# Layer 0's three copies on ScalarE, one place later in a three-layer interaction kernel

## The diff under test

In every layer-1 place but the first, ScalarE no longer makes the two factor halves and the direct half at the place's end. It makes them in the place behind it, after that place's first high parts (`s_highs(n, 0)`) and the high parts of the group in SBUF (`p_highs`), and before its second high parts (`s_highs(n, 1)`). The waits in front of the copies are the same, and so are the copies. The other engines' programs are unchanged.

```diff
+            def next_factor(n):
+
+                s = ORDER[n][1] + 1
+                act.wait_ge(s_l0, s + 1)
+                act.wait_ge(s_pu, g_pu(n, 2))
+                dup(1, s)
+                direct(0, s)
+
...
                 p_highs(n, 0)
                 p_highs(n, 1)
                 load_next(n, 1)
+                if n >= 2 and ORDER[n - 1][0] == 1 and ORDER[n - 1][1] + 1 < STEPS:
+                    next_factor(n - 1)
                 if l == 1 and FIRST_POOL0 <= s + 1 < STEPS:
                     tail_high(s + 1)
                 s_highs(n, 1)
...
-                if l == 1 and s + 1 < STEPS:
-                    act.wait_ge(s_l0, s + 2)
-                    act.wait_ge(s_pu, g_pu(n, 2))
-                    dup(1, s + 1)
-                    direct(0, s + 1)
+                if n == 0:
+                    next_factor(n)
```

## The program it belongs to

```python
e = stack([tbl_f[ids[:, f]] for f in range(39)], axis=1)        # 1024 x 39 x 16
x0 = xk = e
for idx, (W, b) in enumerate([(w0, b0), (w1, b1), (w2, b2)]):   # W: 39 x fk x 128
    z = relu(einsum('bhd,bkd,hks->bsd', x0, xk, W) + b[None, :, None])
    if idx != 2:
        xk = z[:, :64, :]            # the next layer's factor
        direct.append(z[:, 64:, :])
    else:
        direct.append(z)
z = sum(concatenate(direct, axis=1), axis=-1)                   # 1024 x 256
h = concatenate([z, dense_ctx], axis=1)
y = relu(relu(h @ W_top1 + b_top1) @ W_top2 + b_top2) @ W_top3
```

## Where the time went without the edit

| | before |
|---|---|
| time, median of 3 runs (lowest to highest) | 1304.46 us (1304.05 to 1306.1) |
| the profiled execution's own time | 1303.04 us |
| its span in the trace | 1301.2 us |
| granted TensorE clock, mean of the span | 0.986 |
| TensorE (PE) busy | 1177.2 us, 90% |
| VectorE (DVE) busy | 1093.0 us, 84% |
| GpSimd (POOL) busy | 883.0 us, 68% |
| ScalarE (ACT) busy | 561.2 us, 43% |
| TensorE busy between 600 and 900 us | 297.39 us |
| VectorE busy between 600 and 900 us | 276.60 us |
| ScalarE busy between 600 and 900 us | 141.14 us |
| DMA engines' mean share between 600 and 900 us | 0.88 |

### Profiler output for the unedited kernel

The page is one execution under the profiler, slowest core; times in us unless marked ns, Lnnn a source line. Parts: engine busy times, 40 slices in busy tenths (PEclk is TensorE's granted clock), DMA queues, the critical chain, the costliest instruction groups (busy, mean ns, idle before and its releaser), DMA issues.

```text
span 1301.2 us, 11792 instructions
## 1 busy us (share of the span) xinstructions
PE 1177.2 (90%) x3800; PEld 719.1 (55%) x3800; DVE 1093.0 (84%) x689; ACT 561.2 (43%) x607; POOL 883.0 (68%) x560
## 2 busy tenths in 40 slices
PE   0044999999999999999999999999999999999978
PEld 0022555666566666556665666666565656666546
DVE  2046899989999999999999999999999999999972
ACT  0020544445444444444454444444444544444434
POOL 6766577888777777778887877777785554453210
PEclk9987999999999999999999999999999999999989
DMA  5399999899899888888988988888889888885210
GB/s 116 52 223 231 215 246 246 218 242 238 214 240 229 217 244 215 212 227 243 235 210 221 265 222 217 222 221 236 218 218 242 235 207 237 225 212 144 58 44 1
DMA packets 205838, 265.39 MB, mean 204 GB/s; under 512 B 71458, under 2 KB 83810, under 8 KB 204947
## 3 DMA queue, kind: packets, MB, share of 16 engines
q1 hardware_dynamic: 152048, 187.32, 54.5%
q10 hardware_dynamic: 43744, 74.74, 23.9%
q0 software_dynamic: 9984, 2.58, 2.0%
HBM read 261.83 MB, written 9.51 MB: 209 GB/s over the span
## 4 chain that ended last, share of the span: by engine, by line
DVE 54%; issue 22%; PE 10%; POOL 7%; ACT 4%; ACTq 1%; DVEq 0%; DMA 0%; POOLq 0%
DVE s_low L836 21%; DVE prod L826 18%; DVE prod_ps L812 12%; POOL emb L436 6%; PE z_ps L544 3%; ACT s_high L653 3%; PE z_ps L491 2%; DVE logits L848 1%; DVE logits L843 1%; ACTq L277 1%; ACT direct L682 1%; PE z_ps L520 1%; PE z_ps L509 1%; PE z_ps L592 1%; PE z_ps L593 1%
## 5 line engine op out<-in xcount | busy, mean ns | idle before, releaser
L461 POOL TENSOR_TENSOR plow<-prod,p_high 128x1024 fp32r<-128x1024 f32 x128 | 307.0, 2404 | 255.9 <-ACT p_high L662 254.9
L544 PE MATMUL z_ps<-prod,w 128*128 128x512 f32 x1024 | 462.3, 594 | 0.0
L826 DVE TENSOR_TENSOR prod<-x_pair,x_dup 128x2048 f32<-128x2048 f32 x192 | 437.7, 2280 | 4.0 <-DMA x_pair<-x_scratch 4.0
L653 ACT CAST s_high<-prod_ps 128x1536 fp32r<-128x1536 f32 (+1 forms) x192 | 249.6, 1300 | 356.4 <-DVE prod_ps L812 351.6
L436 POOL DMA_INDIRECT emb<-tbl,ids_all x312 | 303.5, 973 | 109.1 <-issue 102.0
L836 DVE TENSOR_TENSOR s_low<-prod_ps,s_high 128x1536 fp32r<-128x1536 f32 (+1 forms) x192 | 302.1, 1574 | 68.5 <-ACT s_high L653 68.5
L812 DVE TENSOR_TENSOR prod_ps<-x_pair,x_dup 128x1536 f32<-128x1536 f32 (+1 forms) x192 | 304.2, 1584 | 27.3 <-ACT x_dup L676 10.5
L544 PEld LDWEIGHTS z_ps<-prod,w 128*128 128x128 f32 x1024 | 194.9, 190 | 195.8 <-issue 185.2
L491 PE MATMUL z_ps<-x_shift,w 128*128 128x512 f32 x372 | 173.6, 605 | 78.9 <-DVE x_shift L855 76.8
L509 PE MATMUL z_ps<-s_high,w_hi 128*128 128x512 f32 x512 | 228.0, 445 | 11.6 <-ACT direct L687 5.9
L445 POOL TENSOR_TENSOR x_shift<-x_shift,x_rep 128x1536 f32<-128x1536 f32 x58 | 201.0, 3469 | 0.4
(11 more groups left out here) (80 smaller groups left out, 601.3 us busy)
## 6 DMA issues: line engine op xcount, KB each, us to landing
x_pair<-x_scratch SPq DMA_DIRECT2D x96, 512.0 KB, 7.1
x_shift<-x_scratch SPq DMA_DIRECT2D x60, 768.0 KB
x_pair<-x_scratch ACTq DMA_DIRECT2D x180, 256.0 KB, 5.6
x_pair<-x_scratch SPq DMA_DIRECT2D x64, 384.0 KB, 5.1
x_pair<-x_scratch ACTq DMA_DIRECT2D x120, 192.0 KB, 5.8
x_rep<-x_scratch SPq DMA_DIRECT2D x186, 78.0 KB
x_pair<-x_scratch SPq DMA_DIRECT2D x44, 256.0 KB, 7.0
tail_a<-x_scratch SPq DMA_DIRECT2D x93, 64.0 KB
```

Source lines behind the costliest of these rows:

```text
L461: nc.gpsimd.tensor_tensor(plow[:, at:at + 2, :], prod[:, at:at + 2, :], p_high[:, 2 * j:2 * j + 2, :].bitcast(FP32), ALU.subtract).then_in ...
L544: last = nc.tensor.matmul(z_ps[l][:, :], w_32[:, plain_at(l, t), :], prod[:, U_SLOT[k] + t - a, :], start=False, stop=False)
L653: nc.scalar.copy(s_high[:, g % 2, 0:b - a, :], prod_ps[:, 0:b - a, :]).then_inc(s_hs, 1)
L826: nc.vector.tensor_tensor(prod[:, at:at + b - a, :], x0_pair[:, s % 2, a:b, :], x_in(l, s)[:, :].unsqueeze(1).to_broadcast([S, b - a, N]), ...
```

## Expected

The prediction took TensorE to bound the kernel: about 30 pairs times 0.48 us is 14 us, and 1304.5 - 14.4 = 1290 us, with 1285 to 1297 us in 8 of 10 cases.

## Timing with the edit

The kernel now needs 1.6% less time.

The changed kernel takes 1284.41 us (median of 4 runs, 1282.94 to 1285.13); the kernel before took 1304.26 us beside it (4 runs). The ratio is 0.9844, with a 95% interval of 0.9827 to 0.9861: it is faster, by 19.9 us. The two profiled executions (1303.04 and 1285.13 us) stand 17.9 us apart, and so do their spans (1301.2 and 1283.3 us).

The account below looks back on a forecast made before the run.

Parts of the forecast that it names:

- What sets the pair: Steady part, 250 to 1,200 us: TensorE bounds the pair repeated every 35.75 us, though VectorE looks just as full.
- What caused the gain: Next place's first cast: starting near 651.6 instead of 654.57 lets VectorE on some 2.3 us earlier, little reaching the end.
- What the copies delay: Second high parts: 2.0 us of copies precede their cast; its low parts end near 661.4, before TensorE asks at 663.1.
- the feared growth of TensorE's wait, to 1319 us: Second high parts: copies hold them up, TensorE's wait grows half a microsecond, 15 us more in all; chance of slower 0.04.
- 30 pairs times 0.48 us is 14 us: Second group's low parts on TensorE: 0.48 us lost once a pair would go, 14.4 us off 1304.5.
- has under 1% to give: TensorE between 600 and 900 us: busy 297.39 of 300 us, so under 1% could be gained.

## Afterwards

### Why the prediction was right in its mechanism and too small in its size

The prediction was 1290 us, 14.4 us less than before; measured were 1284.41 us, 19.9 us less, and 0.6 us below the stated range of 1285 to 1297. A place is one layer (1 or 2) of one step; a pair is a layer-1 place and the layer-2 place behind it, and it repeats through the steady part. The high parts are what ScalarE's cast rounds off a product, the low parts what VectorE or GpSimd has left after subtracting them.

**What sets the pair: right.** The prediction said that TensorE bounds the repeating pair of places and that VectorE only looks as full. With the copies behind the first cast, TensorE runs 299.99 of 300 us and the pair falls only from 35.75 to 35.14 us, though VectorE's idle time of 2.38 us for the first high parts went altogether. With only the direct half's copy moved (0.68 of 2.04 us), VectorE still idled 1.77 us a pair, and the kernel took 1285.63 us against 1303.55.

**What caused the gain: right, and shown.** ScalarE made three copies of layer 0's result, 2.04 us, between layer 0's last matmul and the cast of the next place's first high parts. That made the way from that matmul over ScalarE and VectorE back to TensorE's matmul on the second group's low parts 11.89 us, where TensorE has 11.40 us of other work. Moving the copies alone, with ScalarE still waiting 6.4 us in each pair for layer 0's last matmul, took 1284.05 us, as fast as the full change. One more copy of 0.68 us in that way made each pair 0.69 us longer and the kernel 1324.01 us.

**What the copies delay: right that nothing comes late, and the close times are partly chance.** Counted from the start of layer 0's last matmul, the prediction put the end of the second group's cast 7.8 us after it (659.5 - 651.69) and the end of its low parts 9.7 us after it; the trace has 7.81 (650.45 + 1.45 - 644.09) and 9.67 (652.00 + 1.76 - 644.09), and TensorE asks at 11.40. So the feared growth of TensorE's wait, to 1319 us, did not come: neither that cast nor those low parts are late for TensorE. But the prediction had the copies end 6.2 us after that matmul (657.9 - 651.69) and the cast follow at once. In the trace they end at 5.33 us (649.42 - 644.09), since the first cast began 0.84 us ahead of that matmul and not beside it, and the second cast then waits 1.02 us for TensorE to free its buffer, a wait that the prediction did not have at this point. The two errors nearly cancel.

**The step that failed: "30 pairs times 0.48 us is 14 us", taken as the whole of what TensorE loses.** The term had the right place and the wrong size: a pair shrank by 0.61 us, from 35.75 to 35.14. The 0.48 us is how late the first matmul on the low parts begins, and the engine loses more after it. The next matmul on them begins 0.34 us later instead of 0.23, so a pair costs 0.48 + 0.11, about 0.6 us. The prediction also said that TensorE "has under 1% to give", by its busy time of 297.39 of 300 us. Its own 0.48 us in 35.75 is 1.3% already, and 1.7% was measured: "busy" hid a part of the wait. The rows of before show it in the three matmuls together. Timeline of the kernel before, TensorE:

```profile
627.83 0.96 PE L520 MATMUL z_ps<-s_low,w_hi 128*128 128x512 f32 x3 [0.33 <-DVE s_low L836]
```

They take 0.96 us there, and 0.84 in the kernel after. The surest reading would have been TensorE's own work in a whole pair without its gaps, and not a single gap.

**What was left out: the last layer-1 place.** The prediction counted it at most as one of its 30 pairs, at 0.48 us; it brought 1.5. Layer 0 is over there, so TensorE has less to do, and VectorE's lateness costs it more. Timeline of the kernel before, TensorE, in the last layer-1 place:

```profile
1213.26 0.39 PE L529 MATMUL z_ps<-p_high,w_lo 128*128 128x512 f32 x1
1214.15 0.50 PE L509 MATMUL z_ps<-s_high,w_hi 128*128 128x512 f32 x1 [0.51 <-ACT s_high L653]
...
1215.42 0.39 PE L511 MATMUL z_ps<-s_high,w_lo 128*128 128x512 f32 x1
1216.48 0.96 PE L520 MATMUL z_ps<-s_low,w_hi 128*128 128x512 f32 x3 [0.67 <-DVE s_low L836]
```

and of the kernel after:

```profile
1196.07 0.39 PE L529 MATMUL z_ps<-p_high,w_lo 128*128 128x512 f32 x1
1196.30 0.39 PE L509 MATMUL z_ps<-s_high,w_hi 128*128 128x512 f32 x1
...
1197.43 0.39 PE L511 MATMUL z_ps<-s_high,w_lo 128*128 128x512 f32 x1
1197.82 0.96 PE L520 MATMUL z_ps<-s_low,w_hi 128*128 128x512 f32 x3
```

The first of the two gaps falls from 0.89 to 0.23 us, the second from 1.06 to 0.39: with the slower restart that is 1.5 us in this place. Here VectorE's lead is worth something, and moving only the direct half's copy does not bring it: that kernel's trace has the same two gaps at 0.78 and 1.06 us, which is most of the 1.6 us by which it is slower than the kernel in which all three copies moved and the waits stayed (1285.63 against 1284.05).

**The sum of the two profiled executions.** Each stretch ends at the first high-part matmul of the same place in both traces:

| stretch of the kernel before | before, us | after, us | less |
|---|---|---|---|
| start to 177.59 (fourth place) | 177.59 | 176.79 | 0.80 |
| 28 pairs, to 1178.57 | 1000.98 | 985.27 | 15.71 |
| last places, to 1248.92 | 70.35 | 68.20 | 2.15 |
| the last layer-2 place and the dense network | 52.28 | 53.03 | -0.75 |
| span | 1301.20 | 1283.29 | 17.91 |

28 pairs at 0.61 would be 17.1 us. 1.11 us of that was lost in one pair of the profiled run after, where TensorE waited for layer 0's products from GpSimd:

```profile
237.84 2.81 PE L491 MATMUL z_ps<-x_shift,w 128*128 128x512 f32 x6 [0.87 <-POOL x_shift L445]
```

and 0.25 in another. With the waits for layer 0's last matmul left in place, the trace had 28 steady pairs between 35.12 and 35.14 us and no such slip, so they come and go. The last places' 2.15 us are a 29th gap of 0.6 and the 1.5 of the last layer-1 place. The 0.80 us at the start is not the change's: at an earlier matmul of layer 0 (132.46 us in the kernel before), ahead of the first copy that moved, the kernel after already led by 0.89 us, and four more kernels, the same as the kernel before up to there, led by 0.06 to 1.42 us. Why the end took 0.75 us longer stays open. Without the slips the sum is 17.1 + 2.15 + about 0.1, some 19.3 us, and 19.9 was measured.

**The range.** It began at 1285, as if 0.48 us a pair and a little more were the most that TensorE could give. By the Trainium skill, "Perfetto Trace Analysis", section "Identifying the Most-Contended Engine", the busy share of matmuls is not a good measure of how close TensorE is to its roofline. This case's trace agrees: between 600 and 900 us TensorE's busy time grew by 0.9%, while its rate of work, by the length of the pair, grew by 1.7%.

### What to carry to other kernels

Where a loop has two nearly full engines, measure the way of each round trip (from one engine's matmul over the others back to it) against that engine's own work between the two ends: only the excess is worth anything, here 0.49 of 2.38 us, and a third of the change would have brought nine tenths of the gain. Size the excess by the length of the whole period without the gap, or by instructions done in a stretch, not by the gap that the waits list, which misses the slower restart and hides in "busy". Then look at the places that differ from the loop, the last ones above all, since the same lead can be worth more where the bounding engine has less to do, here 1.5 us in one place against 0.6 in a pair.

### What the runs showed of the hardware

- After a gap TensorE's next matmul also comes late: in the kernel with one more copy, high-part matmuls that stand 0.23 us apart elsewhere stand 0.33 apart (671.59 to 671.92) right behind a gap of 0.45 us. In the kernel before the matmul behind the gap of 0.71 us is followed after 0.34 us, so a stall of 0.48 us cost 0.60 us. Why the restart is slow no run shows.
- The spacing in a steady row, 0.23 us for 512 columns at a granted clock of 1.00, is near what the Trainium skill gives, "TensorE: Matmul & The Clock Gate", section "Back-to-back issue gap": 216 ns for the isolated gap at N = 512. The same page's lower figure of some 131 ns a matmul at N = 512 for a stream with weight loads was not reached in these rows.
- On ScalarE the count of partitions hardly mattered for an activation from PSUM of 512 columns: it took 0.68 us with 32 partitions, 0.65 to 0.68 with 64 and 0.69 with 128. The columns did: casts of 128 partitions took 1.02 us for 1,024 columns and 1.44 for 1,536.
